# Two transformer layers in fp32: every product as one plain fp32 product, instead of products of split high and low parts

## The edit

- Weights, activations, q, k and hidden values are plain fp32 and nothing is split. A product over the depth of 288 is three plain products (128, 128 and 33 rows, the last with the bias row), and fc2 is 9 products a tile of tokens.
- The q and k weights are padded by GpSimd and ScalarE to 32 columns a head, so that their product writes the stack of four heads by itself; the `sel` products and their copies are gone. A head has 18 rows at one of four offsets, and `s2` has 19.
- The maxima are written into columns of a 128x128 tile that is zero elsewhere; TensorE transposes it, and VectorE adds the result to the q stack. The split, ScalarE's copy and the DMA are gone, and the lead of `s1` is 9 steps instead of 13.
- The attention output stays transposed: one product with a spreading matrix (`sum`) gives the sums, VectorE inverts them, GpSimd multiplies, and the projection is four products of 128 rows that read it directly. The transposes `ot` and `tro` are gone.
- All weights of both layers have their own place in SBUF and are loaded once, without a staging ring; the gates are multiplied into w_proj and w_fc2 in place.

```diff
-          (1, ((1, 0), (1, 1))), (0, ((0, 0), (0, 1))), (0, ((0, 2), (1, 0))), (0, ((1, 1), (1, 2))))
-
 GROUP = 4
 GROUPS = HEADS // GROUP
+PAD = 32
+MXROW = HD
...
 VW = HD + 1
-VPAD = (HEADS - 1) * VW + 32
+VPAD = (HEADS - 1) * VW + PAD
...
 NS = 2 * GROUPS * PER_GROUP
...
+AHEAD = 9
...
 MX_RING = 4
...
             if s % PER_PAIR == PER_PAIR - 1:
-                m = s // PER_PAIR
-                at[t + 1].append(("mx_hi", layer, m))
-                at[t + 2].append(("mx_lo", layer, m))
-                at[t + 3].append(("mx", layer, m))
-                at[t + 4].append(("mx_out", layer, m))
+                at[t + 2].append(("mx", layer, s // PER_PAIR))
...
-        w_proj = sb("w_proj", (P, 5, C), F32R)
-        w_fc1 = sb("w_fc1", (P, 5, FF), F32R)
-        w_fc2 = sb("w_fc2", (P, 2, FT, C), F32R)
-        w_stage = sb("w_stage", (P, W_RING, FF))
-        q_stack = sb("q_stack", (P, HP, TOK), F32R)
-        k_stack = sb("k_stack", (P, HP, TOK), F32R)
-        qk_hi = sb("qk_hi", (P, QK_RING, 2, HALF), F32R)
-        qk_lo = sb("qk_lo", (P, QK_RING, 2, HALF), F32R)
-        sel = sb("sel", (P, 2, 2, 3, P), F32R)
+        w_raw = sb("w_raw", (P, KC, 2 * C))
+        w_v = [sb(f"w_v{n}", (P, KC, C)) for n in range(LAYERS)]
+        w_qk = [sb(f"w_qk{n}", (P, KC, 2, HEADS, PAD)) for n in range(LAYERS)]
+
+        w_proj = [sb(f"w_proj{n}", (P, GROUPS, C)) for n in range(LAYERS)]
+        w_fc1 = [sb(f"w_fc1{n}", (P, KC, FF)) for n in range(LAYERS)]
+        w_fc2 = [sb(f"w_fc2{n}", (P, FT, C)) for n in range(LAYERS)]
+        ada = sb("ada", (P, KC, 6 * C))
+
+        q_stack = sb("q_stack", (P, GROUPS, TOK))
...
-            def split_products(ps, left, right):
-
-                for i, (a, w) in enumerate(pairs):
-                    mm(ps, left(a if left.acts else w), right(w if left.acts else a), start=(i == 0), stop=False)
-                return mm(ps, left(4), right(4), start=False, stop=True)
...
+            def by_weights(ps, w, act):
+
+                for k in range(KC):
+                    r = rows_of(k)
+                    last = mm(ps, w(slice(0, r), k), act[0:r, k, :], start=(k == 0), stop=(k == KC - 1))
+                return last
+
...
                 elif kind == "qk":
                     layer, h, u = args
-                    pe.wait_ge(lo_done[0], 2 * (2 * layer + h + 1))
-                    weights_ready(pe, layer, W_QKV_TAIL)
-                    ps, done = bank_to_fill(pe, *step)
...
-                                              Acts(0, slice(0, HALF)))
-                    last.then_inc(done, 1)
-                elif kind == "sel":
-                    layer, h, e = args
-                    u, both = STACKS[e]
-                    r = qk_use(layer, h, u) % QK_RING
-                    pe.wait_ge(sel_set, 1)
-                    taken_out(pe, "qk", layer, h, u)
-                    ps, done = bank_to_fill(pe, *step)
-                    for b, (tile, lp) in enumerate(both):
-                        which, _ = pair_heads(u, tile, lp)
-                        half = ps[:, HALF * b:HALF * (b + 1)]
-                        mm(half, sel[:, which, 0, lp, :], qk_hi[:, r, tile, :], start=True, stop=False)
-                        last = mm(half, sel[:, which, 1, lp, :], qk_lo[:, r, tile, :], start=False, stop=True)
+                    which, g0 = QK_UNITS[u]
+                    taken_out(pe, "tr_main", 0, layer, h)
+                    taken_out(pe, "tr_tail", 0, layer, h)
+                    pe.wait_ge(h_ones, 1)
+                    pe.wait_ge(bias_row, layer + 1)
...
+                    ps, done = bank_to_fill(pe, *step)
+                    for b in range(2):
+                        heads = slice(GROUP * (g0 + b), GROUP * (g0 + b + 1))
+                        last = by_weights(ps[:, HALF * b:HALF * (b + 1)],
+                                          lambda rows, k: w_qk[layer][rows, k, which, heads, :].rearrange("p j c -> p (j c)"), hact[0])
                     last.then_inc(done, 1)
...
                 elif kind == "s1":
                     layer, s = args
-                    h, p, qt, i = s // 32, s // 4 % HP, s // 2 % 2, s % 2
...
-                    rows, q0 = slice(SIDE * i, SIDE * i + KS), HALF * h + P * qt
-                    mm(ps[:, :], q_stack[rows, p, q0:q0 + P], k_stack[rows, p, :], start=True, stop=True).then_inc(done, 1)
+                    h, g, j, qt = s // 32, s // 8 % 4, 2 * (s // 4 % 2) + s % 2, s // 2 % 2
+                    if s % PER_GROUP == 0:
+                        for hh in range(2):
+                            taken_out(pe, "qk", layer, hh, QK_UNITS.index((1, g // 2 * 2)))
+                        taken_out(pe, "qk", layer, h, QK_UNITS.index((0, g // 2 * 2)))
+                    ps, done = bank_to_fill(pe, *step)
+                    rows, q0 = slice(PAD * j, PAD * j + KS), HALF * h + P * qt
+                    mm(ps[:, :], q_stack[rows, g, q0:q0 + P], k_stack[rows, g, :], start=True, stop=True).then_inc(done, 1)
                 elif kind == "mx":
                     layer, m = args
-                    r = pair_no(layer, m) % MX_RING
-                    pe.wait_ge(mx_lo, pair_no(layer, m) + 1)
-                    ps, done = bank_to_fill(pe, *step)
-                    for qt in range(2):
-                        last = tr(ps[0:4, P * qt:P * (qt + 1)], mx_part[:, r, qt, :, :].rearrange("p i a -> p (i a)").bitcast(F32), ident[:, :])
+                    taken_out(pe, "s1", layer, PER_PAIR * m + PER_PAIR - 1)
+                    ps, done = bank_to_fill(pe, *step)
+                    for qt in range(HT):
+                        last = tr(ps[:, P * qt:P * (qt + 1)], mx[:, m % MX_RING, qt, :], ident[:, :])
                     last.then_inc(done, 1)
                 elif kind == "s2":
                     layer, t = args
                     h, g, kk, j = t // 32, t // 8 % 4, t // 4 % 2, t % 4
-                    p, i = 2 * g + j // 2, j % 2
-                    if kk == 0 and i == 0:
...
-                    rows = slice(SIDE * i, SIDE * i + KM)
+                    if kk == 0 and j % 2 == 0:
+                        taken_out(pe, "mx", layer, 2 * (t // 8) + j // 2)
+                    ps, done = bank_to_fill(pe, *step)
+                    rows = slice(PAD * j, PAD * j + KM)
                     for a in range(2):
                         kt = 2 * kk + a
-                        last = mm(ps[:, HALF * a:HALF * (a + 1)], k_stack[rows, p, P * kt:P * (kt + 1)],
-                                  q_stack[rows, p, HALF * h:HALF * (h + 1)], start=True, stop=True)
+                        last = mm(ps[:, HALF * a:HALF * (a + 1)], k_stack[rows, g, P * kt:P * (kt + 1)],
+                                  q_stack[rows, g, HALF * h:HALF * (h + 1)], start=True, stop=True)
                     last.then_inc(done, 1)
...
+                elif kind == "sum":
                     layer, g = args
...
-                    for i in range(HT):
-                        last = tr(ps[:, P * i:P * (i + 1)], o_sb[:, P * i:P * (i + 1)], ident[:, :])
-                    last.then_inc(done, 1)
-                elif kind == "tro":
-                    layer, h = args
-                    pe.wait_ge(on_ready, 2 * layer + h + 1)
-                    transposes(on, ("tro_main",) + args, ("tro_tail",) + args)
+                    mm(ps[:, 0:HALF], spread[:, :, :].rearrange("p j c -> p (j c)"), o_sb[:, G % 2, :], start=True, stop=True).then_inc(done, 1)
                 elif kind == "proj":
                     layer, tt = args
-                    taken_out(pe, "tro_main", layer, tt // HT)
-                    taken_out(pe, "tro_tail", layer, tt // HT)
-                    weights_ready(pe, layer, W_PROJ_TAIL)
-                    ps, done = bank_to_fill(pe, *step)
-                    split_products(ps[:, 0:C], Acts(1, slice(P * (tt % HT), P * (tt % HT + 1))),
-                                   Weights(w_proj, slice(0, C))).then_inc(done, 1)
+                    pe.wait_ge(o_ready, 2 * GROUPS * layer + GROUPS * (tt // HT + 1))
+                    pe.wait_ge(proj_gated, layer + 1)
+                    ps, done = bank_to_fill(pe, *step)
+                    for g in range(GROUPS):
+                        last = mm(ps[:, 0:C], o_n[:, tt // HT, g, tile_of(tt)], w_proj[layer][:, g, :], start=(g == 0), stop=(g == GROUPS - 1))
+                    last.then_inc(done, 1)
...
                     ps, done = bank_to_fill(pe, *step)
                     for f in range(2 * u, min(2 * u + 2, FT)):
-                        last = split_products(ps[:, HALF * (f % 2):HALF * (f % 2 + 1)], Weights(w_fc1, slice(P * f, P * (f + 1))),
-                                              Acts(1, slice(0, HALF)))
+                        last = by_weights(ps[:, HALF * (f % 2):HALF * (f % 2 + 1)], lambda rows, k: w_fc1[layer][rows, k, P * f:P * (f + 1)], hact[1])
...
-                        if c == 1:
-                            pe.wait_ge(hid_lo_pool, H + 1)
+                    h = tt // HT
```

(180 more changed lines are left out.)

744 lines of the change are left out of this document (201 added, 543 removed).

## The program it belongs to

```python
# per layer; x is (512, 288) on each core; H = 16 heads of D = 18; FF = 1152
ada = silu(c) @ W_ada + b_ada            # six vectors of 288: shift, scale, gate, twice
h = modulate(layernorm(x), shift_msa, scale_msa)
q, k, v = h @ W_q, h @ W_k, h @ W_v      # (+ bias in layer 0)
attn = softmax(q @ k.T * D ** -0.5)      # 512 x 512 for each head
x = x + gate_msa * ((attn @ v) @ W_proj + b_proj)
h = modulate(layernorm(x), shift_mlp, scale_mlp)
x = x + gate_mlp * (gelu(h @ W_fc1 + b_fc1) @ W_fc2 + b_fc2)
```

## Baseline

| what | value |
|---|---|
| median of 3 runs | 415.29 us (413.84 to 439.38) |
| the profiled execution's own time | 415.27 us |
| span of its slowest core | 413.5 us (all cores 393.0 to 413.5) |
| granted TensorE clock, mean of that core | 0.81 of full speed |
| TensorE matmuls busy | 314.1 us (76%), 2030 instructions |
| TensorE weight loads busy | 222.5 us (54%) |
| VectorE busy | 207.4 us (50%) |
| ScalarE busy | 150.4 us (36%) |
| GpSimd busy | 88.1 us (21%) |
| chain that ended last | PE 51%, issue 23%, DVE 11%, ACT 6%, POOL 4%, DMA 3% |

### Its profile

How to read it: one execution, slowest core, us unless ns; L and a number is a source line. 1 busy time by engine, 2 the same in 40 slices (tenths; PEclk the granted TensorE clock), 3 DMA queues, 4 the chain that set the end, 5 groups by cost and what they waited for, 6 DMA issues and landing times.

```text
span 413.5 us, 5748 instructions; the slowest of 8 cores (393.0 to 413.5 us)
## 1 busy us (share of the span) xinstructions
PE 314.1 (76%) x2030; PEld 222.5 (54%) x2030; DVE 207.4 (50%) x423; ACT 150.4 (36%) x325; POOL 88.1 (21%) x70
## 2 busy tenths in 40 slices
PE   0485889389997875699579946688877777795897
PEld 0184636265444442376479946556444443573897
DVE  5354106964527747510465762477677535202742
ACT  1323211133436742435512113125677423456030
POOL 5300008806002023100032468008000002000301
PEclk9999656767569986569689986698899757697799
DMA  7840006302200120030000301001000000000000
GB/s 165 240 97 2 0 0 173 115 2 74 66 0 3 46 68 11 1 97 2 0 2 2 101 17 41 0 23 51 2 4 3 1 2 1 2 0 0 6 27 29
DMA packets 11740, 15.22 MB, mean 37 GB/s; under 512 B 3312, under 2 KB 8916, under 8 KB 11712
## 3 DMA queue, kind: packets, MB, share of 16 engines
q1 hardware_dynamic: 11712, 14.85, 12.9%
HBM read 14.12 MB, written 0.59 MB: 36 GB/s over the span
## 4 chain that ended last, share of the span: by engine, by line
PE 51%; issue 23%; DVE 11%; ACT 6%; POOL 4%; DMA 3%; SPq 2%; DVEq 0%; ACTq 0%; POOLq 0%
PE ps L558 15%; PE ps L703 7%; PE ps L685 5%; PE ps L747 5%; PE ps L665 3%; PE ps L612 3%; PE ps L646 2%; PE ps L601 2%; PE ps L559 2%; DVE mx L1047 2%; PE ps L647 2%; PE ps L672 2%; DMA lomask<-low_rows_const 2%; ACT hf L793 1%; DVE mx_part L1054 1%
## 5 line engine op out<-in xcount | busy, mean ns | idle before, releaser
L1047 DVE TENSOR_REDUCE mx<-ps 128x1 f32<-128x512 f32 x128 | 85.6, 686 | 69.2 <-PE ps L665 69.0
L855 ACT ACTIVATE probs<-ps 128x512 f32<-128x512 f32 x128 | 74.9, 593 | 82.4 <-PE ps L685 81.4
L685 PE MATMUL ps<-q_stack,k_stack 56*128 56x256 f32 x256 | 65.7, 362 | 4.6 <-ACT probs L855 4.4
L665 PE MATMUL ps<-k_stack,q_stack 54*128 54x512 f32 x128 | 63.3, 560 | 0.5 <-DVE mx L1047 0.5
L685 PEld LDWEIGHTS ps<-q_stack,k_stack 56*128 56x128 f32 x256 | 41.7, 221 | 34.9 <-issue 33.0
L703 PE MATMUL ps<-probs,v_sb 128*32 128x256 f32 x512 | 44.4, 476 | 1.6 <-ACT probs L855 1.6
L558 PE MATMUL ps<-hpre,w_qkv 128*108 128x256 f32 (+1 forms) x144 | 25.5, 325 | 12.8 <-DVE hpre L1019 12.8
L646 PE MATMUL ps<-qk_hi,sel 128*128 128x256 f32 x64 | 22.4, 367 | 16.0 <-issue 15.5
L558 PE MATMUL ps<-hpost,w_fc 128*128 128x256 f32 x216 | 33.6, 299 | 0.9 <-ACT uf L883 0.9
L747 PE MATMUL ps<-w_fc,hid 128*128 128x288 f32 x216 | 32.6, 311 | 0.2 <-DVE hid L1105 0.2
L672 PE MATMUL ps<-ident,mx_part 128*4 128x128 f32 x64 | 14.2, 309 | 24.0 <-DVE mx_part L1054 20.5
(11 more groups left out here) (127 smaller groups left out, 459.5 us busy)
## 6 DMA issues: line engine op xcount, KB each, us to landing
w_stage<-L_cond_W_fc SPq DMA_DIRECT2D x4, 576.0 KB
w_stage<-L_cond_fc_w SPq DMA_DIRECT2D x4, 576.0 KB
uf<-L_cond_ada_w SPq DMA_DIRECT2D x3, 576.0 KB
probs<-L_cond_W_ada SPq DMA_DIRECT2D x2, 576.0 KB
q_stack<-hid SPq DMA_DIRECT2D x64, 2.0 KB
w_stage<-L_cond_W_qkv SPq DMA_DIRECT2D x2, 432.0 KB
residual<-x SPq DMA_DIRECT2D x2, 288.0 KB, 5.3
uf<-L_cond_W_ada SPq DMA_DIRECT2D x1, 576.0 KB
```

The source lines that it names most:

```text
L665: mm(ps[:, :], q_stack[rows, p, q0:q0 + P], k_stack[rows, p, :], start=True, stop=True).then_inc(done, 1)
L685: last = mm(ps[:, HALF * a:HALF * (a + 1)], k_stack[rows, p, P * kt:P * (kt + 1)], q_stack[rows, p, HALF * h:HALF * (h + 1)], start=True, ...
L855: fn(probs[:, n % 2, t % GROUP, :], ps[:, :], ACT.Exp, scale=SCALE).then_inc(free, 1)
L1047: v.tensor_reduce(mx[:, no % MX_RING, qt, i:i + 1], ps[:, :], AX.X, ALU.max, negate=True).then_inc(free, 1)
```

## Measured

The edit cost 67.6% of the run time.

The changed kernel takes 694.44 us (median of 4 runs, 688.29 to 694.66) against 418.04 us for the kernel before, measured beside it. The ratio is 1.676, with a 95% interval of 1.670 to 1.681: 276 us slower, and far beyond the upper end of the forecast range of 440 to 565 us.

The account below looks back on a forecast made before the run. TensorE was taken to bound the kernel. From 415 us, linear layers add 50, scores add 97, and waits and transposes give back 65: 497, stated as 495 us, range 440 to 565.

Parts of the forecast that it names:

- what bounds the kernel: Whole kernel: TensorE bounds it, busy 73.35 of 95 us and 72.35 of 93 us in the two attention stages.
- the sign: Whole kernel: slower, chance 0.88; within 2%, 0.05; faster by over 2%, 0.07.
- waits and transposes together: TensorE over the span: 65 us given back from its idle time and the dropped transposes.
- the scores: s1 and s2 in attention: 1.0 us a step instead of 0.43, adding 77 us at full clock, 97 at 0.79.
- The way to the other side: Attention: s1 and s2 overlap fully within 0.43 us a step, clock rises, time near 395 us; faster by over 2%: 0.07.
- the price of a linear product: Linear layers: 0.45 to 0.50 us a plain product, 332 replacing 876 split ones, +40 us at full clock.
- the clock: TensorE: new scores priced at 0.79, attention stages before at 0.77 and 0.81; might fall with a denser TensorE.

## Afterwards

### Why the forecast had the direction but missed the size

**The main cause.** The forecast was 495 us, slower; 694 us was measured. What makes up most of the difference is TensorE at half clock for most of the run, which goes with the few rows that many of the new products occupy. Filled with zero rows, with the same columns and the same number of products, the changed kernel took 462 us: 128 instead of 33 rows in the third chunk gave back 167 us alone, 32 instead of 18 and 19 rows in the scores 66 us, both together 232 us. Some 28 us of that are a price of the short chunk apart from the clock (below). The kernel with both fillings, at a clock of 0.91 to 0.93, is still about 45 us over the kernel before; that is the costlier work.

**Right: what bounds the kernel, and the sign.** The forecast said that TensorE bounds it and that fewer but plain products cost it more than the splits. TensorE's busy time went from 314 to 638 us, and the chain of waits from 51% to 91% TensorE. VectorE's and ScalarE's relief (44 and 28 us of busy time) is worth only what TensorE waited for them: its idle time fell from 99 to 48 us. The forecast gave back 65 us for waits and transposes together; the waits alone came to 51 us, and to 41 us with both fillings.

**Right at full clock, by a guess: the scores.** The forecast guessed 1.0 us a step, for scores that overlap in half: 77 us more at full clock, 97 in all at 0.79. In a stretch at clock 1.00 two steps took 2.03 us; some pairs of steps, with two s1 side by side, took 1.08. With the scores alone in plain fp32, in the layout of the kernel before, the kernel took 475.1 us against 413.3 and 414.7, 61 us more. The way to the other side that the forecast named, scores at no more than today's 0.43 us a step and a rising clock, did not come. The overlap of s1 and s2 in different row groups is real: with a product of all 128 rows put between them (0.5 us) each took 2.0 us alone at half clock, where both had taken 1.95 us together, and the kernel rose from 694 to 953 us. The page "TensorE: Matmul & The Clock Gate" of the Trainium skill says in its Part 3, on packing small matmuls, that products in different row groups run concurrently; the trace agrees, and here two side by side took together what one alone took.

**A little low: the price of a linear product.** The forecast took 0.45 to 0.50 us for a plain product of 256 columns at full clock, from the pv products. With 128, 128 and 33 rows it was 0.56 us; with the last chunk filled to 128 rows 0.44 us. So the price was right for full products, and the short chunk adds about a quarter. On the 228 products of q/k, v and fc1 that is some 28 us (an estimate from these two prices). The page "TensorEngine Tiling (Array Packing)" of the Trainium skill states under its key properties that changing the tiling mode drains the engine. The 3 us that filling took off 48 records at the same clock agree with that; no run here isolates a drain.

**Wrong: the clock.** This is the step that failed. The forecast priced the new work at 0.79, the clock of the attention stages before, which is 30 us over its own sum at full clock; and it allowed only for a fall "with a denser TensorE". The clock did fall, to about 0.58 over the run, which cost some 200 us (an estimate: the 232 us of both fillings less the 28 of the short chunk). Density is not the reason. With the scores in plain fp32 over 54 and 56 rows TensorE was busier than before (84% against 76%) and the attention stages stood at 0.93. With 18 and 19 rows TensorE was busy for 90.00 of 90 us, from 440 to 530 us, at 0.50; filled to 32 rows in the same row groups, the stage rose from 0.54 to 0.65. The same holds for the linear part: q and k of the first layer took 25.27 us in all eight cores with a chunk of 33 rows, and 12.3 to 13.6 us with 128, of which the added ones were zeros. So with more rows in the products the clock is higher, whatever numbers are in the added rows.

**What fits that, and what does not.** In the slowest core of the changed kernel the clock rises for longer only in or behind stretches of projection and fc2 products, which have 128 rows throughout: at about 220 us, in projection products that began at 217.4 us, and at about 322 us, in those that began at 316.8 us. Three short rises, the first at about 159 us, stand in or behind products for the condition vectors. It falls at about 162 us, amid scores and without an idle moment of TensorE, and at about 237 us, in the second of two idle stretches of 1.4 and 1.7 us. It stays up through q and k at 373 us, which have the same chunk of 33 rows that at 20 us did not bring it up. And few rows do not always bring it down: fc1 of the late half ran at full clock (15.22 us) in 6 of the 16 stretches of eight cores and two layers, and at half clock (27 us) in the other ten. With the chunk filled it took 11.89 us in all 16. The page "TensorE: Matmul & The Clock Gate" of the Trainium skill says in its Part 1 that the default is the low of two levels, 1.2 and 2.4 GHz, and that activity releases it. The trace agrees on the two levels; it differs if activity is read as the busy share of this profile, since 90 us without a pause did not release it.

**Single scores type.** With the scores rounded to fp32r but still 18 and 19 rows, the kernel took 535.7 us and its second attention stage stood at 0.60. So the type changes the amount of work (scores keep TensorE busy for 83 instead of 229 us) and leaves the clock's trouble in attention.

**Not settled.** How the occupied rows of two concurrent products count together, why filling the scores alone brought their stage only to 0.65, and what decides in fc1 between full and half clock, are open. For the linear part the rows themselves are not told apart from the change between products of 33 and of 128 rows: filling the chunk ended both, and no run filled it only in part. In the scores the filling left the row groups as they were, so there it is the rows; but some 12 of the 66 us that it gave came in fc1, which it didn't touch. Dense products of 128 rows ahead of each s1 did not raise the clock in attention, and they broke the overlap. Ahead of each unit of fc1 they went with full clock in all 16 stretches; but with the scores in fp32r, and no such products, all 16 were at full clock too.

### What to carry to other kernels

Read the granted clock together with the rows that the products occupy, before carrying it over to a change: products over 18 or 33 of 128 rows can run at half clock without one idle moment of TensorE, as here for 90 us. Where a depth doesn't divide, try the last chunk filled to 128 rows with zeros, and small heads over their whole row group: at full clock two steps of scores took 2.0 us with 18 rows and with 32, and here the zeros were worth 232 of 694 us. And where products in different row groups run side by side, put nothing of full depth between them; here that cost 259 us.

### What the runs showed of the hardware that was not expected

- Added rows of zeros raise the clock: q and k in 12.78 us instead of 25.27 us, the kernel in 527.8 instead of 694.4 us.
- The level of the clock that a profile shows before its first recorded change is not to be trusted. It read 1.00 for the first 159 us of the changed kernel, in which 48 records took 25.27 us; the same 48 took 13.46 us later at a recorded 1.00.
- A lone s1 of 512 columns over 18 rows in plain fp32 takes 2.0 us at half clock, and s1 beside s2, with as many columns again, 1.95 us for both.
- The same fc1 products with a chunk of 33 rows took 15.22 us in some cores and 27 us in others of one execution; with 128 rows 11.89 us in all.
- A chunk of 33 rows between chunks of 128 costs 0.06 us a record at full clock (13.46 against 10.52 us for 48 records).
